# One scan of 128x1024 in place of two of 128x512 in each state step of a Mamba layer

### What does this kernel compute?

```python
dA = jnp.exp(dt[..., None] * A)                       # decay, (batch, time, channel, state)
dBu = (dt * u)[..., None] * Bm[:, :, None, :]
h[t] = dA[t] * h[t-1] + dBu[t]                        # by associative_scan over time
y = jnp.einsum('blds,bls->bld', h, Cm) + u * D
```

### Which lines change?

The two PSUM tiles of a step become one of two banks, and one scan runs over both halves of the channels as one row of 1024. The decay at the first time of the second half is set to zero once in each of the three buffers, and ScalarE no longer writes that element. The scan waits for both injections and both decays, and reports both halves at its end. `inject` and `read_out` keep their text.

```diff
         psB = ps("psB", [P, L])
-        psX = [ps(f"psX{c}", [P, L]) for c in range(NC)]
+        psX_room = ps("psX", [P, NC, L])
+        psX = [psX_room[:, c] for c in range(NC)]
...
-                    act.activation(dA[n % AHEAD][:, c, :], dt[b % 2][:, c, :], ACT.Exp, scale=Aneg[:, c, s:s + 1])\
+                    act.activation(dA[n % AHEAD][:, c, c:], dt[b % 2][:, c, c:], ACT.Exp, scale=Aneg[:, c, s:s + 1])\
                        .then_inc(S["dA_ok"], 1)
...
             def scan(n):
                 if n >= AHEAD:
                     dve.wait_ge(S["hC_ok"], NC * (n - AHEAD + 1))
-                for c in range(NC):
-                    dve.wait_ge(S["dBu_ok"], NC * n + c + 1)
-                    dve.wait_ge(S["dA_ok"], NC * n + c + 1)
-                    dve.tensor_tensor_scan(hs[n % AHEAD][:, c, :], dA[n % AHEAD][:, c, :], psX[c][:, :], 0.0,
-                                           ALU.mult, ALU.add).then_inc(S["h_ok"], 1)
+                if n == 0:
+                    dve.wait_ge(S["carry_ok"], AHEAD)
+                dve.wait_ge(S["dBu_ok"], NC * (n + 1))
+                dve.wait_ge(S["dA_ok"], NC * (n + 1))
+                dve.tensor_tensor_scan(hs[n % AHEAD].rearrange("p c t -> p (c t)"),
+                                       dA[n % AHEAD][:, :, :].rearrange("p c t -> p (c t)"),
+                                       psX_room[:, :, :].rearrange("p c t -> p (c t)"), 0.0,
+                                       ALU.mult, ALU.add).then_inc(S["h_ok"], NC)
...
             flat = "p c t -> p (c t)"
+            for decays in dA:
+                pool.memset(decays[:, 1, 0:1], 0.0).then_inc(S["carry_ok"], 1)
```

More of the change, by code:

```diff
@@ L221, in build @@
                 dtlow_ok dt_mm av_ok rv_ok zz_ok ww_ok lw_ok nc_ok tv_ok dt_ok dtu_ok
-                Bb_mm dBu_ok dA_ok h_ok hC_ok sum_mm
+                Bb_mm dBu_ok dA_ok carry_ok h_ok hC_ok sum_mm
                 yz_ok yzT_mm yzT_ok op_mm x1_ok nr_ok xe_ok base_ok xeT_mm xeT_ok aff_mm mx_ok gex_ok hot_ok
```

### Where does the old version spend its time?

How to read it: one execution, slowest core, us unless ns; L and a number is a source line. 1 busy time by engine, 2 the same in 40 slices (tenths; PEclk the granted TensorE clock), 3 DMA queues, 4 the chain that set the end, 5 groups by cost and what they waited for, 6 DMA issues and landing times. The chain is left out here.

```text
span 438.0 us, 6100 instructions
## 1 busy us (share of the span) xinstructions
PE 288.9 (66%) x1710; PEld 227.0 (52%) x1710; DVE 327.9 (75%) x629; ACT 240.4 (55%) x516; POOL 225.6 (52%) x200
## 2 busy tenths in 40 slices
PE   3960297645679573745995642579969688976970
PEld 2420275444547333533662531369868588865960
DVE  5138996999989999999699999979899944311001
ACT  3259456797245719624183591419749346744750
POOL 5001364699565466946456577885545710171303
PEclk9995599996589958568796765659989899999995
DMA  7953211120311113021111110193323145255531
GB/s 206 348 150 142 72 50 48 51 85 16 117 49 64 56 27 97 1 96 50 48 48 51 49 49 18 43 307 134 118 78 121 50 163 165 81 164 179 197 111 53
DMA packets 36561, 43.28 MB, mean 99 GB/s; under 512 B 3035, under 2 KB 26052, under 8 KB 36529
## 3 DMA queue, kind: packets, MB, share of 16 engines
q1 hardware_dynamic: 34528, 40.33, 28.3%
q0 software_dynamic: 1200, 2.30, 1.8%
q10 hardware_dynamic: 800, 0.27, 0.2%
HBM read 25.99 MB, written 7.08 MB: 76 GB/s over the span
## 5 line engine op out<-in xcount | busy, mean ns | idle before, releaser
L1384 POOL TENSOR_TENSOR hC_room<-hs_room,Cb 128x512 f32<-128x512 f32 x127 | 159.3, 1278 | 129.8 <-DVE hs_room L1136 121.9
L1136 DVE TENSOR_TENSOR_SCAN hs_room<-dA,psX 128x512 f32<-128x512 f32 x128 | 148.8, 1204 | 0.0
L586 PE MATMUL psB<-parts,pick 96*128 96x512 bf16 x64 | 29.5, 461 | 102.4 <-DVE psX L1128 101.8
L593 PE MATMUL psY<-ident,hC_room 128*128 128x128 f32 x512 | 86.9, 326 | 0.8 <-POOL hC_room L1384 0.8
L593 PEld LDWEIGHTS psY<-ident,hC_room 128*128 128x128 f32 x512 | 77.5, 171 | 11.6 <-issue 5.7
L586 PEld LDWEIGHTS psB<-parts,pick 96*128 96x128 bf16 x64 | 6.5, 102 | 121.9 <-issue 120.3
L1128 DVE TENSOR_TENSOR psX<-room,psB 128x512 f32<-128x512 f32 x64 | 40.9, 685 | 8.6 <-PE psB L586 8.6
L892 ACT ACTIVATE dA<-room,Aneg 128x512 f32<-128x512 f32 x64 | 42.4, 713 | 8.3 <-DVE hs_room L1136 8.1
L892 ACT ACTIVATE dA<-dt,Aneg 128x512 f32<-128x512 f32 x64 | 42.6, 721 | 7.5 <-DVE hs_room L1136 7.5
L1128 DVE TENSOR_TENSOR psX<-dtu,psB 128x512 f32<-128x512 f32 x64 | 41.0, 687 | 5.8 <-PE psB L586 5.8
L940 ACT ACTIVATE hh<-psU,w1s 128x128 f32<-128x128 f32 x104 | 29.8, 374 | 22.9 <-PE psU L713 22.8
(11 more groups left out here) (229 smaller groups left out, 466.5 us busy)
## 6 DMA issues: line engine op xcount, KB each, us to landing
Cb<-c_rows SPq DMA_DIRECT2D x32, 512.0 KB, 3.8
w1s<-w_raw SPq DMA_DIRECT2D x37, 259.0 KB, 2.5
w_raw<-in_L_ffn_w_dram SPq DMA_DIRECT2D x16, 256.0 KB, 5.9
x_tiles<-xe SPq DMA_DIRECT2D x7, 256.0 KB, 4.1
room<-x_tiles SPq DMA_DIRECT2D x5, 256.0 KB, 3.3
y_tiles<-room SPq DMA_DIRECT2D x5, 256.0 KB, 3.4
xt<-in_L_attn_x_dram SPq DMA_DIRECT2D x4, 256.0 KB, 3.4
out_dram<-base SPq DMA_DIRECT2D x8, 128.0 KB, 1.9
```

The lines of the kernel that those rows point to most:

```text
L586: pe.matmul(psB[:, :], pick[:, s:s + 1].broadcast_to([3 * BC, P]), parts[b % 2][:, :], start=True, stop=True).then_inc(S["Bb_mm"], 1)
L593: t = pe.matmul(psY[:, j, c * P:(c + 1) * P], src[:, c, j * P:(j + 1) * P], ident[:, :], start=first and j % 2 == 0 and c == 0, stop=True, ...
L1136: dve.tensor_tensor_scan(hs[n % AHEAD][:, c, :], dA[n % AHEAD][:, c, :], psX[c][:, :], 0.0, ALU.mult, ALU.add).then_inc(S["h_ok"], 1)
L1384: pool.tensor_tensor(hC[n % AHEAD][:, c, :], hs[n % AHEAD][:, c, :], Cb[n // PAIR % RING][:, n % PAIR, :], ALU.mult).then_inc(S["hC_ok"], 1)
```

### How long did it take before?

| | |
|---|---|
| median of the timed runs | 433.62 us |
| the profiled execution | 439.77 us, span 438.0 us |
| busy | PE 288.9 us, DVE 327.9, ACT 240.4, POOL 225.6 |
| granted TensorE clock, mean | 0.818 |
| DVE busy in 110 to 180 us | 66.96 of 70 us |
| DVE busy in 180 to 250 us | 65.73 of 70 us |
| DVE busy in 320 to 350 us | 29.31 of 30 us |
| DVE busy in 350 to 381 us | 13.41 of 31 us |

### Faster or slower?

Slower: a run takes 7.4% more time than it did.

The changed kernel takes 469.71 us (median of 4 runs, 468.31 to 470.75), the kernel before 436.39 us (median of 4, 433.46 to 443.30). The ratio is 1.074, with a 95% interval of 1.069 to 1.079: slower by about 7%, outside the range of 434 to 445 us. (A fourth run of the kernel before, 443.30 us, moved its median up from 433.62.)

What follows compares the result with a forecast made beforehand. VectorE's time per state step was taken as the bound: +0.17 us in roughly 30 plain steps and about +0.05 in 34 others, 5 + 2 = 7 us, less a little where TensorE is late, giving 439.5 us, range 434 to 445.

Steps and rivals of the forecast that it cites:

- VectorE sets the pace through the state steps: State steps: VectorE runs nearly back to back, its injections waiting 8.6 + 5.8 us for TensorE, so its time per step counts.
- One scan of 1024 takes about 2.26 us, against 2.33 for a pair: Scans of each step: one fixed cost of 0.17 us goes, half already hidden by overlap; -0.07 us a step.
- The overlaps become gaps of 0.03 us: Between injection and scan, and scan and next injection: overlaps of about 0.09 us become 0.03 us gaps, 2 x 0.12 us.
- Only 30 plain steps pay, the other 34 a little (+0.05 us): Plain steps lose 0.17 us each; steps with other VectorE work between scan and injection about 0.05; 5 + 2 us.
- GpSimd begins 1.1 us later, and that costs nothing: GpSimd's products in each step: start 1.1 us later, free because of three buffers and TensorE summing two steps behind.
- The way to the other side, a long scan of near 2.1 us and free hand-overs, about 431 us: Strongest counter-case, state steps: larger fixed scan cost paid once, only overlap lost; steps shorten some 0.05 us, kernel near 431.

Runs made afterwards that it cites:

- the two-scan kernel: The kernel before, its two scans kept, with the first scan waiting for both injections and the next step's first injection for both scans: 450.76 us, ratio 1.024.

### Why was the prediction wrong?

The change was forecast to cost 6 us on a kernel of about 434, and it cost 33 (436.4 to 469.7 us, ratio 1.074). The main cause is that joining the scans made VectorE wait for itself at both ends of each scan: the gaps between injection and scan went from 5.8 us of overlap to 13.3 us of idle time in 64 steps, and those from scan to injection rose by 3.0 us (in the median from 0.08 us of overlap to 0.10 us of idle time, partly made up by shorter waits for TensorE). That is 22 of the 29.7 us that the state steps lost. The second cause, 9.8 us, is that GpSimd's products, which can now start only when both halves are scanned, run beside VectorE's other short operations wherever such work follows the scan, and hold them up.

- **VectorE sets the pace through the state steps.** Right. In the changed kernel its waits for TensorE were even shorter, 12.0 us against 14.3, and the 29.7 us that its state steps lost are nearly the whole loss of the profiled execution, 438.0 to 469.0 us.
- **One scan of 1024 takes about 2.26 us, against 2.33 for a pair.** Right in the main: 2.286 us, and 2.5 us gained over 64 steps, where 0.07 us each would have made 4.5. Of the 0.12 us by which the long scan is shorter than two of 1.204 us, their overlap had already hidden 0.08, so joining them had little to give.
- **The overlaps become gaps of 0.03 us.** This is the step that failed most. The 0.03 us came from a chain of short operations in which each waits for its predecessor only. The scan waits for three things, and the measured gap is 0.20 us ahead of the scan and 0.10 us ahead of the injection. With the kernel before and its two scans, but with the first scan of a step made to wait for both injections and the next injection for both scans, the gaps were 0.09 and 0.10 us and the kernel took 450.8 us; these hand-overs alone cost 12.8 us of state steps. The single scan pays more because two waiting instructions (separate entries of VectorE's queue that only wait for semaphores) stand ahead of it, and the one that is met last stands first. With the waits in the other order one is left there, the gap is 0.13 us, and the kernel took 463.3 us in place of 469.7. The other 0.04 us down to 0.09 go with the order within that one instruction in the records; no run changed this order alone. A gap of 0.03 us stands only where the wait for the injections rides on the scan itself, in three steps of the two-scan kernel. The Trainium skill, "Perfetto Trace Analysis", § Identifying Dependency Chains, says that an instruction that waits on several engines may get separate semaphore instructions, with the further conditions, put ahead of it; the records agree, with 50 ns for one of them and 69 ns from the start of the first to the start of the second.
- **Only 30 plain steps pay, the other 34 a little (+0.05 us).** Wrong in size: the 0.29 us from overlap to gap are paid ahead of nearly all 64 scans, whether or not other work stands before the injections, so a step with other work loses far more than 0.05 us. Such steps are spared only the hand-over behind the scan. Of the steps, 34 are plain and 29 have other work in them, not 30 and 34; this matters little.
- **GpSimd begins 1.1 us later, and that costs nothing.** Wrong, and with it the second part of the loss was missed. As a matter of buffers and of who waits for GpSimd it was right: with the products held back further still, to the next scan, nothing starved and the changed kernel went from 469.7 to 449.8 us. But the time at which a product runs decides what it runs beside. In the kernel before with two scans, starting the products after the second one, and nothing else changed, took VectorE's other operations from 81.1 to 90.3 us of durations and the kernel to 450.2 us. An operation on 8 elements took up to 1.18 us beside a product and 0.17 us otherwise. Over all records of the state steps, operations that end within 0.06 us of a product's end exceed the shortest time of their kind by 16.8 us in the kernel before and by 26.1 in the changed one, and that is 9.3 of the 9.8 us. The sign was already in the kernel before, where one such operation of a chain had a mean of 936 ns and the others 171 to 345.
- **The way to the other side, a long scan of near 2.1 us and free hand-overs, about 431 us.** Neither came: 2.286 us, and the hand-overs were what cost.

The parts do not add up to the last microsecond. The tight waits cost 12.8 us and the later products 11.0 us, each alone on two scans; the 0.11 us by which the gap ahead of the single scan is longer than with two (0.20 less 0.09) make 7.2 us in 64 steps, and the scans give 2.5 back: 28.5 of 29.7 us. With one waiting instruction and the products held the kernel still took 447.9 us, 1.3% above the one before (0.4 to 2.2%), although its other operations then were 12 us shorter than there: the remaining hand-over of 0.13 us and 0.10 us eats that. Whether this remainder can be removed while one scan covers both halves, by having the wait for the injections ride on every scan or other VectorE work stand between injection and scan, was not tried.

### What carries over to other kernels?

Two independent instructions that follow each other can hide each other's start and end, as here by 0.08 us; before they are joined, one should look at what else the second one hid, since a joined instruction waits for its own predecessor and makes its successor wait. Where such a wait cannot be avoided, the wait that is met last should be the last in the list, so that nothing is left to handle behind it: here that alone took the gap from 0.20 to 0.13 us. And when an engine's start is moved, the question is not only whether it has slack but which instructions of other engines it will then run beside: the kernel's cheapest repair was to let GpSimd work later.

### What did the runs show of the hardware that was not expected?

- A wait that has long been met is not free: as a separate instruction behind a wait that has just been met it delayed the scan by 0.07 us, 201 against 132 ns, in 62 of 64 steps. Where the just-met wait stands decides the gap: 34 ns on the scan itself (three steps), 89 ns as the second condition of one waiting instruction, 132 ns as the first of one, 201 ns with another waiting instruction behind it.
- VectorE's products and scalings of tensors in SBUF, when they start beside one of GpSimd's products, last at least until it ends, also the form with one tensor input: the scaling of 8 elements took 172 ns in the mean with the products beside the scan and 918 ns with them beside it. Not every operation on SBUF is held: in the changed kernel reductions over 32 elements took 175 to 186 ns beside a product and 174 to 186 elsewhere, and the batch-norm statistics never took over 294 ns, although 22 of 24 ran beside one. The scan of 1024 with one input in PSUM took 2,286 ns whether the products ran mostly behind it or beside it.
- In the kernel before, too, VectorE's other operations took 81.1 us, where each at the shortest time of its kind in any of the eight kernels would make 57.0. Of the 24 us between, 20 are in operations that end within 0.06 us of the end of a GpSimd instruction, most of them products: so much was held up before any change.
